# Where a fused attention kernel computes its value products: first scores ahead of them, twelve of 16 groups spread over steps 1 to 5

**Profiler page.** How to read it: one execution, slowest core, us unless ns; L and a number is a source line. 1 busy time by engine, 2 the same in 40 slices (tenths; PEclk the granted TensorE clock), 3 DMA queues, 4 the chain that set the end, 5 groups by cost and what they waited for, 6 DMA issues and landing times.

```text
span 419.5 us, 8459 instructions
## 1 busy us (share of the span) xinstructions
PE 323.5 (77%) x3273; PEld 269.3 (64%) x3273; DVE 292.4 (70%) x562; ACT 250.9 (60%) x380; POOL 124.6 (30%) x193
## 2 busy tenths in 40 slices
PE   7789846779869999997817999999998000079997
PEld 7577635457758888886607888877887000068886
DVE  5689987694695575664988434448999999865331
ACT  1465746785647767667677433349986699743330
POOL 7503620684663599654412700000000000000000
PEclk9999968898999999999977999999999655559999
DMA  9991144081552344500000000000000000001111
GB/s 180 369 366 81 38 143 148 0 181 34 108 109 60 74 98 101 109 2 4 0 1 2 2 0 0 0 0 0 0 0 1 0 0 0 0 13 52 50 52 50
DMA packets 21478, 25.45 MB, mean 61 GB/s; under 512 B 9105, under 2 KB 18322, under 8 KB 21410
## 3 DMA queue, kind: packets, MB, share of 16 engines
q1 hardware_dynamic: 17698, 24.32, 21.8%
q10 hardware_dynamic: 3712, 0.60, 1.1%
q0 software_dynamic: 32, 0.03, 0.0%
HBM read 12.59 MB, written 4.46 MB: 41 GB/s over the span
## 4 chain that ended last, share of the span: by engine, by line
PE 40%; DVE 34%; ACT 13%; issue 5%; DMA 3%; POOL 2%; SPq 2%; ACTq 0%; POOLq 0%; DVEq 0%
PE ps L1742 11%; PE ps L1716 11%; PE ps L1561 5%; PE ps L1549 4%; DVE arena L1301 4%; DVE mxs L1305 4%; DMA arena<-in_x 3%; DVE arena L1147 3%; ACT arena L873 3%; DVE negm L1141 3%; ACT arena L865 2%; DVE st L983 2%; DVE mxs L1310 2%; DVE mxs L1001 2%; POOL arena L532 2%
## 5 line engine op out<-in xcount | busy, mean ns | idle before, releaser
L1716 PE MATMUL ps<-arena 128*128 (+1 forms) x384 | 89.1, 393 | 0.8 <-ACT arena L827 0.8
L1716 PEld LDWEIGHTS ps<-arena 128*128 128x128 f32 x384 | 72.5, 190 | 17.0 <-ACT arena L827 2.0
L827 ACT ACTIVATE arena<-ps 128x544 f32 (+1 forms) x48 | 29.7, 623 | 34.6 <-PE ps L1716 34.5
L1742 PE MATMUL ps<-arena 128*128 128x256 f32 x204 | 47.2, 396 | 2.8 <-ACT arena L885 2.8
L1742 PEld LDWEIGHTS ps<-arena 128*128 128x128 f32 x204 | 40.7, 200 | 9.2 <-ACT arena L885 3.1
L1141 DVE TENSOR_REDUCE negm<-ps 128x8 f32<-128x544 f32 x32 | 23.0, 718 | 33.8 <-PE ps L1538 33.8
L717 ACT ACTIVATE arena<-arena,sc 128x544 f32<-128x544 f32 x32 | 23.9, 748 | 33.7 <-DVE arena L1147 33.7
L1549 PE MATMUL ps<-ident,arena 128*68 128x128 f32 x256 | 34.2, 278 | 7.2 <-ACT arena L724 7.2
L1561 PEld LDWEIGHTS ps<-arena 128*64 128x64 f32 x1024 | 32.5, 138 | 6.6 <-issue 6.6
L1266 DVE TENSOR_REDUCE mxs<-arena x24 | 17.3, 720 | 27.9 <-ACT arena L827 27.9
L1561 PE MATMUL ps<-arena 128*64 128x17 f32 x1024 | 35.6, 211 | 0.5 <-ACT arena L732 0.5
(11 more groups left out here) (222 smaller groups left out, 685.3 us busy)
## 6 DMA issues: line engine op xcount, KB each, us to landing
arena<-arena SPq DMA_DIRECT2D x64, 136.0 KB, 3.0
arena<-in_x SPq DMA_DIRECT2D x3, 768.0 KB, 11.4
h<-token_scratch SPq DMA_DIRECT2D x1, 2176.0 KB, 9.6
out<-h SPq DMA_DIRECT2D x17, 128.0 KB, 1.7
arena<-in_txt SPq DMA_DIRECT2D x1, 1024.0 KB, 11.3
token_scratch<-in_txt SPq DMA_DIRECT2D x1, 1024.0 KB, 9.9
arena<-in_L_tok_W_mlp SPq DMA_DIRECT2D x3, 256.0 KB, 6.2
arena<-in_L_attn_Wqkv SPq DMA_DIRECT2D x1, 768.0 KB, 9.3
```

Source lines behind the costliest of these rows:

```text
L827: act.activation(dst[:, 2 * m:2 * m + 2, bass.ds(GT * n, GT)], ps[:, 2 * m:2 * m + 2, 0:GT], ACT.Copy).then_inc(sem(f"{which}_out"), 1)
L1716: ins = mm(ps[:, 2 * m + a, 0:GT], w[:, c, P * (2 * m + a):P * (2 * m + a + 1)], x2T[:, c, bass.ds(GT * n, GT)], start=c == 0, stop=c == D ...
L1742: ins = mm(ps[:, t % 4, 0:D], up[:, c, P * t:P * (t + 1)], downT[:, c, :], start=c == 0, stop=c == MC - 1)
```

**Timings so far.**

| what | us |
|---|---|
| time, median of 3 runs | 419.78 (418.95 to 420.16) |
| the profiled execution, its own time | 421.31 |
| its span | 419.5 |
| VectorE's first four low parts (queries) are done | 79.88 |
| first of the 16 copies of pairs 0 and 1 issued | 83.37 |
| first and last value product ahead of attention | 87.64 and 91.32 |
| first scores of step 0 begin | 91.35 |
| row maxima of steps 0 to 6 begin | 92.22, 95.67, 99.96, 104.47, 108.98, 111.62, 115.48 |
| row maxima of steps 10 and 11 begin | 128.99, 132.18 |

**Reference program.**

```python
h = tok(x, ...)                              # 32 x 36 image tokens of 256
h = concatenate([h, txt], axis=1)            # 32 batches, T = 68 tokens, D = 256
def attn(x):                                 # x = layernorm(h)
    qkv = fake_quant(x) @ fake_quant(Wqkv).T + bqkv
    q, k, v = heads(qkv)                     # 16 heads of 16
    scores = einsum('bhqd,bhkd->bhqk', q, k) * D ** -0.5
    p = softmax(scores + causal, axis=-1)
    out = einsum('bhqk,bhkd->bhqd', p, v)
    return fake_quant(merge(out)) @ fake_quant(Wproj).T + bproj
h = h + attn(layernorm(h))
h = h + ffn(layernorm(h))                    # quantised gate, up, down
```

**Change tried.** The queries' copies of pairs 0 and 1 are issued when four low parts are done, and the keys' copies when eight are. TensorE computes the scores of step 0 first, then the groups 0 to 3 in banks 4 to 7, and the other twelve through bank 7 in steps 1 to 5: 4 and 5 in step 1, 6, 7 and 8 in step 2, 9, 10 and 11 in step 3, 12, 13 and 14 in step 4, 15 in step 5. `V_A` is ahead of `turn_p`, `V_B` behind it and `V_C` behind `values`. VectorE and ScalarE copy their groups out in the same steps; those of `V_A` and `V_B` stand behind the step's shift and exponential.

```diff
+        V_A, V_B, V_C = {1: 4, 2: 6, 3: 9, 4: 12, 5: 15}, {1: 5, 2: 7, 3: 10, 4: 13}, {2: 8, 3: 11, 4: 14}
 ...
+            sp.wait_ge(sem("qk_low"), 4)
+            fill_q(0)
+            fill_q(1)
             sp.wait_ge(sem("qk_low"), 8)
-            fill(0)
-            fill(1)
+            fill_k(0)
+            fill_k(1)
 ...
-                               ps[0:T, min(n, 7), :].rearrange("p (b h e) -> p b h e", b=2, e=HD), ACT.Copy,
+                               ps[0:T, min(4 + n, 7), :].rearrange("p (b h e) -> p b h e", b=2, e=HD), ACT.Copy,
 ...
-            for n in (1, 3, 5, 7):
-                out_v(n)
             for k in range(STEPS + 2):
                 if k < STEPS:
                     exps(k)
-                if k < 4:
-                    out_v(9 + 2 * k)
+                if k == 0:
+                    out_v(1)
+                    out_v(3)
+                for at_step in (V_A, V_B):
+                    if at_step.get(k, 0) % 2 == 1:
+                        out_v(at_step[k])
                 for u in (0, 1):
                     if 1 <= k <= STEPS:
                         out_pt(k - 1, u)
                 if k >= 2:
                     out_o(k - 2)
+                if V_C.get(k, 0) % 2 == 1:
+                    out_v(V_C[k])
 ...
-            for n in (0, 2, 4, 6):
-                values_out(n)
 ...
                 if k < STEPS:
                     row_max(k)
                     shift(k)
-                if k < 4:
-                    values_out(8 + 2 * k)
+                if k == 0:
+                    values_out(0)
+                    values_out(2)
+                for at_step in (V_A, V_B):
+                    if at_step.get(k, 1) % 2 == 0:
+                        values_out(at_step[k])
                 if k >= 3:
                     sums_inv(k - 3)
+                if V_C.get(k, 1) % 2 == 0:
+                    values_out(V_C[k])
 ...
             def v_mm(n):
-                bank = min(n, 7)
-                if n < 8:
-                    pe.wait_ge(sem("qk_low"), 13 + n // 2)
+                bank = min(4 + n, 7)
+                if n < 4:
+                    pe.wait_ge(sem("qk_low"), 15 + n // 2)
                 else:
                     v_free(n - 1)
 ...
-            for n in range(8):
-                v_mm(n)
 ...
-            for n in range(4):
-                v_free(n)
+            pe.wait_ge(sem("qk_low"), 14)
             for k in range(STEPS + 2):
-                if k == 1:
-                    for n in (4, 5, 6):
-                        v_free(n)
                 if k < STEPS:
                     scores(k)
-                if k < 4:
-                    v_mm(8 + 2 * k)
+                if k == 0:
+                    for n in range(4):
+                        v_mm(n)
+                if k in V_A:
+                    v_mm(V_A[k])
+                if k == 1:
+                    v_free(0)
+                    v_free(1)
                 if 1 <= k <= STEPS:
                     turn_p(k - 1)
-                if k < 4:
-                    v_mm(9 + 2 * k)
+                if k in V_B:
+                    v_mm(V_B[k])
+                if k == 2:
+                    v_free(2)
                 if k >= 2:
                     values(k - 2)
+                if k in V_C:
+                    v_mm(V_C[k])
```

More of the change, by code:

```diff
@@ L335, in _, with fill_q, fill_k @@
                 "(t p) d -> p t d", p=P)).then_inc(sem("h_in"), 16)
-            def fill(hp):
+            def fill_q(hp):
+                s, m, row = hp % 2, hp // 4, 32 * (hp % 4)
+                for c in range(4):
+                    sp.dma_start(qst[s][c:P:4, :], qk[0][c // 2][row:row + 32, m, :]).then_inc(
+                        sem(f"qk_filled{s}"), 16)
+            def fill_k(hp):
                 s, m, row = hp % 2, hp // 4, 32 * (hp % 4)
@@ L342, in fill @@
                         sem(f"qk_filled{s}"), 16)
-                    sp.dma_start(qst[s][c:P:4, :], qk[0][c // 2][row:row + 32, m, :]).then_inc(
-                        sem(f"qk_filled{s}"), 16)
+            def fill(hp):
+                fill_k(hp)
+                fill_q(hp)
+            sp.wait_ge(sem("qk_low"), 4)
+            fill_q(0)
+            fill_q(1)
             sp.wait_ge(sem("qk_low"), 8)
-            fill(0)
-            fill(1)
+            fill_k(0)
+            fill_k(1)
             sp.wait_ge(sem("qk_low"), 16)
@@ L1125, in values_out @@
                     vals[0:T, 2 * n:2 * n + 2, :, 0:HD],
-                    ps[0:T, min(n, 7), :].rearrange("p (b h e) -> p b h e", b=2, e=HD), C["sv"][0:T],
+                    ps[0:T, min(4 + n, 7), :].rearrange("p (b h e) -> p b h e", b=2, e=HD), C["sv"][0:T],
                     vbias_b[0:T].rearrange("p (h e) -> p h e", e=HD).unsqueeze(1).broadcast_to([T, 2, HEADS, HD]),
```

**After the run.** The kernel now needs 2.6% more time.

The changed kernel takes 431.49 us (median; 428.63 to 434.38) against 419.97 us of the kernel before in the same comparison (418.95 to 420.93): ratio 1.0255, 95% interval 1.0195 to 1.0314. Its four executions stand on two levels, 428.63 and 428.74, and 434.24 and 434.38 us; the mean granted clock is 0.892 and 0.896 on the lower level and 0.882 on the upper one. The profiled execution is of the upper level (434.24 us, span 432.5 us against 419.5). Medians in this document are over all executions of a kernel, while ratios leave out an execution that lies over 1.5% above the fastest of its kernel.

The account below looks back on a forecast made before the run. A loop of waits, no full engine, bounds the first steps: steps 0 and 1 win 1.3 us, steps 2 and 4 lose 3.2, step 3 1.5, step 5 2.0; 4.1 us lost gives 423.9, predicted 423.8 us, range 421.2 to 425.8.

Parts of the forecast that it names:

- the direction: Whole kernel: slower, 4.1 us lost; chance of slower by over 0.3% put at 0.81.
- the loop: First steps: scores, row maxima, shift, VectorE's value copy, next value product, product with the values, scores again set the pace.
- The way to the other side: Waits overlap, steps 2 to 5 take 4.4 us each, earlier start remains: about 419.2 us; faster by over 0.3%: chance 0.08.
- The gain that it gave step 1: Step 1: about 3.5 us against 4.29; steps 0 and 1 together 1.3 us won.
- the waits named: Step 3: group 10 waits for ScalarE's copy behind the exponential, 1.5 us lost; step 5: product needs group 15, 2.0 lost.
- The start: Ahead of step 0: four value products fewer, scores about 1.2 us earlier, row maxima near 90.9 us instead of 92.22.
- after that both kernels do the same work, and I see no slack that gives the difference back: From row maxima of step 6 (near 119.6 us instead of 115.48) on: the loss stays 4.1 us.
- The forecast of 4.1 us: Whole kernel: 4.1 us lost, with row maxima of step 6 near 119.6 us instead of 115.48, or 423.9 us.

**Why the prediction was wrong.**

**What was right: the direction, and the loop.** The prediction said that twelve groups, one at a time through one PSUM bank, lengthen steps 2 to 5, with the row maxima of step 6 near 119.6 us instead of 115.48. They began at 120.28 us. For steps 0 to 5 it said 2.9, 3.5, 5.2, 6.0, 5.2 and 5.9 us; measured were 3.98, 3.47, 5.12, 6.34, 5.12 and 6.16 us. That the sum came within 0.7 us is in part luck, as a start 0.8 us earlier than forecast and a step 0 longer by 1.1 us nearly cancel. The way to the other side that it named, waits that overlap so that steps 2 to 5 take 4.4 us each, did not come about. The gain that it gave step 1 (from 4.29 to 3.5 us) is not owed to the change: in the kernel before with only the queries' copies issued first, step 1 took 3.47 us as well, with the granted clock at 1.00 where it was 0.62 in the profile before. That the waits named were the cause is shown: with ScalarE's copies of groups 9 and 15 moved ahead of the exponentials, steps 3 and 5 fell to 4.40 and 4.82 us and the ratio to the kernel before from 1.0255 (1.0195 to 1.0314) to 1.0123 (1.0070 to 1.0176).

**The start.** The first row maxima were forecast 1.3 us earlier and came 2.1 us earlier in the profile of the changed kernel. The gain is unsteady: the first scores now wait for the copies of keys, and over six profiles with the new order the row maxima of step 0 began between 90.09 and 93.34 us (the latest with products added ahead of them; without these, up to 92.10). In the profile of the changed kernel TensorE stood idle for 3.67 us ahead of them, and its granted clock was 0.80 and 0.77 in the 8 us from 88 us, against 1.00 and 0.96 before. The 16 products of the first four value groups took 3.16 us there, where the 32 of eight groups took 3.68 us before, so some 1.3 us were lost to the clock. That covers the 1.1 us by which step 0 was longer than forecast.

**The step that failed: "after that both kernels do the same work, and I see no slack that gives the difference back".** The work was the same but its time was not: the prediction put at nothing, without a reason, what engines working side by side do to each other once one of them is late, and what TensorE's clock does. From step 6 to step 12 the changed kernel took 26.49 us instead of 19.89, 6.6 us more, and 1.6 us more between attention's last steps and the end. The forecast of 4.1 us was the loss at step 6, which measured 4.8 us; the rest of the 13.0 us between the two profiles was left out.

- Steps 6 and 7: +2.8 us. VectorE's multiplication of 128x48 block scales took 2.44 us in step 6 and 0.72 us in step 7, against 0.25 and 0.19 before, while GpSimd ran its late work (value biases ended at 118.3 us instead of 109.3, output scaling and copies for the tail behind them) without a gap. The Trainium skill says in SBUF — State Buffer, Who interferes with whom, that such a VectorE instruction and a GpSimd instruction can need one shared pair of ports, and that the one that starts first holds it for the whole instruction. The trace agrees in steps 5 and 7, where the multiplication began behind a GpSimd addition and ended 0.05 us behind its end (0.95 and 0.72 us). In step 6 it was passed over by four GpSimd instructions one after the other, of at most 0.73 us each, and ended 0.11 us behind the last. GpSimd's own instructions kept their time (0.40 and 0.72 to 0.73 us).
- Steps 8 to 11: +3.8 us. TensorE was busy for only 1.85 of the 4 us ahead of 128 us and idle in one piece for 3.35 us up to 129.21, and from 128 us it was granted 0.50 of its clock (1.2 GHz) until about 141 us; steps 9 and 10 took 5.26 and 4.30 us instead of 4.11 and 3.19. The Trainium skill tells in TensorE: Matmul & The Clock Gate, What's actually happening, that the engine runs throttled unless activity releases it. The rows of this profile agree in direction; in other kernels of this case the clock fell behind far shorter idle times (1.14 us in one).
- After attention: +1.6 us. The clock was 0.71 and then 0.50 in the 12 us from 204 us, against 1.00 in the same work before (192 to 204 us). This part of the kernel is not touched, and over all eight profiles it took between 228.7 and 231.3 us, so most of it may be chance.

**The main cause of the measured outcome** is that the value groups came late and one at a time. The loop through one bank and the exponential cost 6.9 us in steps 0 to 5 of the profile, 4.8 us after the earlier start is taken off; with added products in TensorE's waits and its clock at 1.00 from 96 us on, these steps still lost 5.9 us. Through that delay GpSimd's work came to lie on VectorE's multiplication (2.8 us; with only ScalarE's copies moved ahead and the multiplication untouched, steps 6 and 7 fell from 10.41 to 8.03 us), TensorE stood idle behind it, and the clock fell (about 4 us in the profile, varying between executions). With ScalarE's copies moved ahead and the stalled multiplication left out, both at once, steps 6 to 11 took 19.45 us, as before (19.89), the clock held there, and the time was 424.61 us, ratio 1.0086 (1.0053 to 1.0119) instead of 1.0255. Each edit alone left the clock falling and the time at 428.09 and 429.30 us. The queries' copies ahead, alone in the kernel before, changed nothing (ratio 1.0019, 0.9984 to 1.0053).

**What stays open.** What starts the fall of the clock is not settled. It fell at about 120, 128, 129, 134 and 136 us in five of the six profiles of the new order. It also fell, near 118 us, in the kernel before with only the queries' copies issued first, with TensorE busy for 2.86 of the 4 us around it; there steps 8 to 11 took 12.98 us against 12.27. So the fall does not need the new order, and that the new order makes it likelier or dearer is argued from single profiles. Products added on TensorE in its idle waits went with a fall only at 136 us and did not prevent it; the stretches from 128 to 136 us, where VectorE mostly sets the pace, remained sparse (busy for 2.95 and 2.35 of 4 us). That the two levels of the changed kernel, 5.6 us apart, are two places of this fall is argued from their mean clocks (0.894 and 0.882), not shown, since only the upper one was profiled. The stall of VectorE's instruction is read from traces alone, as no run took GpSimd's work away. With a GpSimd as busy (4.00 of 4 us), it took 0.21 us in the kernel before, 0.33 us with ScalarE's copies moved ahead and 2.44 us in the changed kernel. What it met differs: in all nine cases of 0.72 us and more it ended 0.04 to 0.12 us behind a GpSimd instruction with two inputs (an addition or a product), while the short ones met copies of about 0.25 us each or an addition that was just ending or just beginning. Why it lost four times in a row in step 6 stays open.

**What to carry to other kernels.**

Before work is moved into gaps, write down each step's loop with the waits in program order on every engine: a copy that stands behind an exponential starts when the exponential ends, however early its data came. Then do not stop at the point where the two kernels do the same work again: look which engines work side by side there when one of them is late, and whether TensorE's stretches become so sparse that the profile's granted clock may drop; here what followed cost 6.6 us up to step 12, more than the 4.8 us lost by step 6. A range should be wide on the slow side when the change thins out TensorE's work: in the six profiles of the new order steps 8 to 11 took between 12.27 and 19.55 us.

**What the runs showed of the hardware that was not expected.**

- A VectorE multiplication of 128x48 elements took 2.44, 2.47 and 2.48 us in three profiles with GpSimd running gapless beside it, and 0.19 to 0.25 us in the kernel before. The maxima (1.71 us) and the reciprocal (0.45 us) around it kept their time. Each of the three ended 0.11 or 0.12 us behind the last of four GpSimd additions and products that stood back to back; where GpSimd was at copies of about 0.25 us each, it took 0.21 to 0.47 us.
- The granted clock fell to 0.50 although 128 products had been added to TensorE's waits, and needed some 10 us to come back (136 to 146 us) with TensorE busy for all of them; in other profiles of the changed order it took 7 to 20 us.
- The clock fell to 0.50 near 118 us in the kernel before with the queries' copies first, behind a wait of TensorE of 1.14 us, and was back at about 124 us.
